# A graph attention stage: GpSimd's row numbers in tiles of their own, and waits moved in front of the clears

## The diff under test

SyncE loads each round's records twice: once into new tiles `index`, which GpSimd's gathers read, and once into `record`, which the other engines read as before. The new tiles are free as soon as VectorE has seen a round's rows arrive (`index_free`). In GpSimd's loop, the wait for the next quarter and the two loads of the block's bounds stand between the issue of a gather and the clear behind it, where before they stood between the clear and the wait for it; the two bounds are loaded behind columns 5 and 6 instead of both behind column 4; and one more clear and wait stand in front of the first gather of a round.

```diff
--- before.py
+++ after.py
@@ -713,6 +713,7 @@
                 return [phase.enter_context(nc.sbuf_tensor(f"a_{name}{s}", shape, dt)) for s in range(2)]
 
             record_loaded, rows_gathered, quarters_used = pair("record_loaded"), pair("rows_gathered"), pair("quarters_used")
+            index_loaded, index_free = pair("index_loaded"), pair("index_free")
             onehot_wide = pair("onehot_wide")
             onehot_ready, T_ready, T_copied, prepared = pair("onehot_ready"), pair("T_ready"), pair("T_copied"), pair("prepared")
             bias_ready, bias_turned, bias_copied = pair("bias_ready"), pair("bias_turned"), pair("bias_copied")
@@ -730,6 +731,7 @@
             pause_done = sem("a_pause_done")
 
             gathered0 = [t[:, :] for t in tiles("gathered", [P, T * TW])]
+            index = tiles("index", [P, T, REC], I32)
             onehot = tiles("onehot", [P, T, NB])
             onehot_bf, onehotT = tiles("onehot_bf", [P, T, P], BF16), tiles("onehotT", [NB, T, P], BF16)
             last_flag, reset, data = tiles("last_flag", [P, T]), tiles("reset", [P, HEADS, T]), tiles("data", [P, HEADS, T])
@@ -817,9 +819,11 @@
 
                 def load_records(s, at):
 
+                    part = edges[bass.ds(at, RE), :].rearrange("(p j) c -> p (j c)", j=T)
+                    sp.wait_ge(index_free[s], count_of(sp, rounds[s]) + 1)
+                    sp.dma_start(index[s][:, :, :].rearrange("p j c -> p (j c)"), part).then_inc(index_loaded[s], 16)
                     sp.wait_ge(ends_ready[s], count_of(sp, rounds[s]) + 1)
-                    sp.dma_start(record[s][:, :, :].rearrange("p j c -> p (j c)"),
-                                 edges[bass.ds(at, RE), :].rearrange("(p j) c -> p (j c)", j=T)).then_inc(record_loaded[s], 16)
+                    sp.dma_start(record[s][:, :, :].rearrange("p j c -> p (j c)"), part).then_inc(record_loaded[s], 16)
                     next_round(sp, rounds[s])
 
                 in_order_of_use(sp, load_records)
@@ -827,28 +831,32 @@
             @block.gpsimd
             def _(pool):
                 rounds = counters(pool, "pool_rounds")
-                def gather(s, beside=None):
-                    found = None
+                def gather(s, loads=()):
+                    found = []
                     before = count_of(pool, rounds[s])
-                    wait_apart(pool, record_loaded[s], before * 16 + 16, 16)
+                    wait_apart(pool, index_loaded[s], before * 16 + 16, 16)
                     wait_apart(pool, quarters_used[s], before * NQ + 1, 1)
+                    pool.memset(pause[:, :], 0.0).then_inc(pause_done, 1)
+                    pool.wait_ge(pause_done, 1)
                     for q, (j0, j1) in enumerate(QUARTERS):
                         for j in range(j0, j1):
                             pool.indirect_dma_start(
                                 out=gathered0[s][:, j * TW:(j + 1) * TW], out_offset=None, in_=table0,
-                                in_offset=bass.IndirectOffsetOnAxis(ap=record[s][:, j, 0:1], axis=0),
+                                in_offset=bass.IndirectOffsetOnAxis(ap=index[s][:, j, 0:1], axis=0),
                             ).then_inc(rows_gathered[s], 16)
+                            if j == j1 - 1 and q < NQ - 1:
+                                wait_apart(pool, quarters_used[s], before * NQ + q + 2, 1)
+                            if j in (5, 6) and loads:
+                                found.append(loads[j - 5]())
                             if j < T - 1:
                                 pool.memset(pause[:, :], 0.0).then_inc(pause_done, 1)
-                            if j == j1 - 1 and q < NQ - 1:
-                                wait_apart(pool, quarters_used[s], before * NQ + q + 2, 1)
-                            if j == QUARTERS[0][1] and beside is not None:
-                                found = beside()
-                            if j < T - 1:
-                                pool.wait_ge(pause_done, j + 1)
+                                pool.wait_ge(pause_done, j + 2)
                     pool.sem_clear(pause_done)
                     next_round(pool, rounds[s])
                     return found
+
+                def bounds(b):
+                    return [lambda e=e: pool.value_load(first_edge[0:1, bass.ds(b + e, 1)], min_val=0, max_val=E) for e in range(2)]
 
                 def further(s, found):
                     lo, hi = found
@@ -858,9 +866,9 @@
 
                 gather(0)
                 with pool.Fori(0, PAIRS - 1) as i:
-                    further(0, gather(1, lambda: edge_range(pool, 2 * i)))
-                    further(1, gather(0, lambda: edge_range(pool, 2 * i + 1)))
-                further(0, gather(1, lambda: edge_range(pool, BLOCKS - 2)))
+                    further(0, gather(1, bounds(2 * i)))
+                    further(1, gather(0, bounds(2 * i + 1)))
+                further(0, gather(1, bounds(BLOCKS - 2)))
                 further(1, edge_range(pool, BLOCKS - 1))
 
             @block.vector
@@ -876,6 +884,7 @@
                     dve.sem_inc(block_done[s], 1)
                     dve.sem_inc(weighted[s], NQ)
                     dve.sem_inc(ends_ready[s], 1)
+                    dve.sem_inc(index_free[s], 1)
                 order.step(dve.tensor_copy(identity_bf[:, :], identity[:, :]))
                 order.step(dve.tensor_copy(column_bf[:, :], column[:, :]))
 
```

## The program it belongs to

```python
h  = relu(layernorm(x))                        # x: 6250 x 256, 100000 edges sorted by dst
# first layer (attention over edges, all float32)
Q, K, V = h@Wq+bq, h@Wk+bk, h@Wv+bv            # 8 heads of 32
s  = sum(Q*K, per head) / sqrt(32)             # one score per node and head
src, dst = edges plus one self loop per node
alpha = leaky_relu(s[src] + s[dst], 0.2)
e  = exp(alpha - segment_max(alpha, dst)[dst])
attn = segment_sum(V[src] * e / segment_sum(e, dst)[dst], dst)
h  = batch_norm(h + attn@Wo + bo)
h  = batch_norm(h + relu(h@W1 + b1)@W2 + b2)
x  = x + h
# second layer: three graph convolutions, widths 256 -> 512 -> 512 -> 256
h  = relu(layernorm(x))
h  = relu(((1+eps1)*h + segment_sum(h[src], dst)) @ w1 + c1)
h  = relu(((1+eps2)*h + segment_sum(h[src], dst)) @ w2 + c2)
out = x + ((1+eps3)*h + segment_sum(h[src], dst)) @ w3 + c3
```

## The kernel as it stood

| what | value |
|---|---|
| median of 3 runs | 5017.15 us (5002.06 to 5043.5) |
| the profiled execution, its time and its span | 5040.07 us, 5038.3 us |
| TensorE busy (matmul) | 3871.3 us, 77% |
| GpSimd busy | 2487.9 us, 49% |
| VectorE busy | 2181.5 us, 43% |
| ScalarE busy | 1462.0 us, 29% |
| gathers of the attention stage (line 837), 850 of them | 808.2 us busy, 1024.5 us idle in front of them |
| granted TensorE clock over the span | 0.883 |

### Profiler output for the unedited kernel

One profiled execution on the slowest core, in us unless ns is written; L12 is line 12 of the kernel. 1 busy time (PEld: TensorE's weight loads), 2 busy tenths in 40 slices (PEclk: granted clock), 3 DMA queues, 4 the chain that ended last, 5 costly groups with the idle time before them and its releaser, 6 DMA issues. The chain is left out here.

```text
span 5038.3 us, 73976 instructions
## 1 busy us (share of the span) xinstructions
PE 3871.3 (77%) x17601; PEld 2522.2 (50%) x17602; DVE 2181.5 (43%) x7998; ACT 1462.0 (29%) x2768; POOL 2487.9 (49%) x3875
## 2 busy tenths in 40 slices
PE   1687656665666666697599999778888888889999
PEld 0222324444444444586477777534444444457777
DVE  3798766665666666535321211122222222222222
ACT  0698212222222222125344444200100101023333
POOL 5100016666666666303444444256666666645655
PEclk9999987777777777796699999889999999989999
DMA  3243223333333333105666666467777777656665
GB/s 98 118 169 158 58 63 93 90 92 84 88 92 90 89 92 92 51 0 139 188 203 182 187 188 203 138 189 210 209 213 209 210 210 213 192 166 193 204 190 171
DMA packets 346735, 733.98 MB, mean 146 GB/s; under 512 B 77407, under 2 KB 171229, under 8 KB 341985
## 3 DMA queue, kind: packets, MB, share of 16 engines
q0 software_dynamic: 176144, 461.72, 32.5%
q10 hardware_dynamic: 100178, 157.63, 10.0%
q1 hardware_dynamic: 70268, 113.00, 6.6%
HBM read 622.28 MB, written 109.84 MB: 145 GB/s over the span
## 5 line engine op out<-in xcount | busy, mean ns | idle before, releaser
L837 POOL DMA_INDIRECT a_gathered<-table,record x850 | 808.2, 951 | 1024.5 <-issue 689.6
L2174 POOL DMA_INDIRECT l_gathered<-table,record x782 | 760.0, 972 | 473.7 <-issue 284.4
L2363 PE MATMUL bank<-l_gathered,l_onehot 128*125 128x512 f32 x1564 | 774.1, 649 | 188.2 <-DMA l_gathered<-table,record 94.6
L1757 POOL DMA_INDIRECT l_gathered<-table,record x578 | 546.8, 946 | 338.7 <-issue 145.1
L2363 PEld LDWEIGHTS bank<-l_gathered,l_onehot 128*125 128x125 f32 x1564 | 312.5, 205 | 627.0 <-issue 475.9
L1182 PE MATMUL bank<-a_gathered,a_onehot 128*125 128x264 f32 x1700 | 548.0, 478 | 93.3 <-DVE a_gathered L986 89.9
L1871 ACT ACTIVATE l_part<-l_packed 128x1000 fp32r<-128x1000 bf16 (+1 forms) x396 | 413.5, 1071 | 567.4 <-PE bank L1946 294.7
L1182 PEld LDWEIGHTS bank<-a_gathered,a_onehot 128*125 128x125 f32 x1700 | 378.9, 234 | 190.1 <-issue 57.8
L1946 PE MATMUL bank<-rows_first,l_part 125*125 125x512 f32 x1650 | 405.9, 405 | 29.4 <-ACT l_part L1871 29.4
L1946 PE MATMUL bank<-rows_last,l_part 125*125 125x512 f32 x1650 | 395.9, 399 | 9.8 <-ACT l_part L1871 9.8
L556 PE MATMUL bank<-d_code_hot,d_low_hot 128*128 128x250 bf16 x875 | 289.8, 378 | 110.2 <-DVE d_code_hot L518 60.9
(11 more groups left out here) (278 smaller groups left out, 5354.6 us busy)
## 6 DMA issues: line engine op xcount, KB each, us to landing
l_packed<-adjacency ACTq DMA_DIRECT2D x265, 250.0 KB
adjacency<-d_stage SPq DMA_DIRECT2D x35, 1562.5 KB
l_packed<-adjacency ACTq DMA_DIRECT2D x132, 281.2 KB
l_gathered<-table,record POOLq DMA_INDIRECT x1360
a_gathered<-table,record POOLq DMA_INDIRECT x850
table<-rows_first POOLq DMA_DIRECT2D x50, 250.0 KB, 3.5
table<-l_work ACTq DMA_DIRECT2D x50, 250.0 KB
l_source_rows<-table ACTq DMA_DIRECT2D x50, 250.0 KB
```

The source lines that it names most:

```text
L837: pool.indirect_dma_start(out=gathered0[s][:, j * TW:(j + 1) * TW], out_offset=None, in_=table0, in_offset=bass.IndirectOffsetOnAxis(ap=re ...
L1757: pool.indirect_dma_start(out=gathered[g][:, j, :], out_offset=None, in_=table, in_offset=bass.IndirectOffsetOnAxis(ap=record[k.t][:, j, 0 ...
L2174: pool.indirect_dma_start(out=gathered[:, j * w:(j + 1) * w], out_offset=None, in_=table, in_offset=bass.IndirectOffsetOnAxis(ap=record[t] ...
L2363: last = pe.matmul(total[0:NB, 0:w], onehot[t][:, j, :], rows[:, j, :], start=False, stop=(j == T - 1), skip_group_check=True)
```

## On the chip

Slower: a run takes 2.1% more time than it did.

| what | before | after |
|---|---|---|
| median on the same chip, 10 runs each | 5026.65 us (5002.06 to 5047.29) | 5125.97 us (5100.08 to 5164.99) |
| ratio after / before, 95% interval | | 1.021 [1.0173, 1.0247] |
| span of the profiled execution | 5038.3 us | 5135.9 us |
| granted TensorE clock over the span | 0.883 | 0.879 |

The account below looks back on a forecast made before the run. Two close limits in the attention stage: GpSimd's gathers and the VectorE, TensorE, ScalarE chain. Net 1.6 us a block frees 80 us of GpSimd time, of which 45 to 50 us shows: 4972 us, range 4925 to 5030 us.

Parts of the forecast that it names:

- Register work hides behind a running gather: GpSimd's attention gathers: quarter waits and bound loads moved in front of the clears hide 3 x 0.53 + 0.40 = 2.0 us a block.
- The leading clear gives back 0.38 us a block: Start of a GpSimd round: the added clear with its wait costs 0.38 us, leaving net 1.6 us a block.
- The second load of the records moves nothing: Record loads: records already arrive a block early; one VectorE increment and 50 small loads cost little.
- What VectorE waits for rows comes back, 45 to 50 us: VectorE's row waits, 92.1 us in 26 cases: some 2 us off 24 of these is gained.
- The rest turns into longer waits of GpSimd for TensorE: What is left of the 80 us of GpSimd time becomes longer waits for TensorE's sums, 123.8 us before.
- the other limit: Attention stage: a block's chain VectorE, TensorE, ScalarE runs close to GpSimd's gathers; GpSimd waits 123.8 us for TensorE's sums.
- The way to a slower kernel that was named: Moved waits lose overlap with the clear: 0.38 us four or five times a block, 5080 us; chance of slower 0.10.

## Review

### Why the prediction was wrong

The kernel became slower by 2.1% (ratio 1.021, interval 1.0173 to 1.0247), where 4972 us, a gain of about 1%, was forecast. The main cause: the waits and loads that stood between GpSimd's clear and its next gather left pauses of about half a microsecond in the stream of gathers, and TensorE's results reached the other engines sooner with those pauses. With the gathers back to back at 1.33 us, VectorE read TensorE's selection of the segment maxima 3.9 us later in the mean of 50 blocks (7.89 us after its input in place of 4.00). The strongest evidence is a run that added only idle clears to the changed kernel, so that the gathers behind three of its columns stood 2.27 us apart: 5004.18 us, ratio 0.9919 [0.9888, 0.995] to the kernel before.

Step by step:

- **Register work hides behind a running gather.** Right. The distance behind the quarters' last columns fell from 1.88 and 1.86 us to 1.33 (columns 3 and 7), and the one behind column 4 from 1.74 to 1.34. Behind column 11 the pause became a wait for TensorE, 3.10 us from gather to gather.
- **The leading clear gives back 0.38 us a block.** Too small to matter either way: alone it took 5053.7 us against 5040.52, ratio 1.0022 [0.9996, 1.0048].
- **The second load of the records moves nothing.** Right: alone it took 5042.88 us against 5039.72, ratio 1.0 [0.9965, 1.0034].
- **What VectorE waits for rows comes back, 45 to 50 us.** The mechanism held, and the size was larger: this wait fell from 92.1 to 18.3 us, and the step from alpha to the next block's scores from 8.96 to 7.20 us, 88 us over 50 blocks.
- **The rest turns into longer waits of GpSimd for TensorE.** Those came, 123.8 to 211.5 us. But the step took for granted that the other limit, the chain of VectorE, TensorE and ScalarE, would be as long as before however densely GpSimd issued its gathers. This is the step that failed. The time from the segment ends to the selected maxima, in which VectorE waits for TensorE, went from 4.00 to 7.89 us, 194 us over 50 blocks. Less the 88 us and about 11 us of small changes in the other steps, that leaves 95 us; from the first block's scores to the last block's the trace gives 97.7 us more.
- **The way to a slower kernel that was named**, register work that does not run behind a gather, did not occur. The time went to that side, which had a chance of 0.10, by another way.

The trace of before had a sign of it, in the wait of VectorE for the alpha sums of TensorE (600 to 2150 us; us in total, times, longest):

```profile
DVE a_alpha L974 <- remote: 208.4, 49, 6.8
```

That is 4.2 us a block, although in the block looked at these 51 matmuls are recorded as done within 1.68 us. A wait for an engine whose own record is that short asks for a second look at when its result is really there; the prediction counted it into the length of the chain.

The clock is not the cause: the mean granted clock in the stage was 0.74 before and 0.72 after, and TensorE's busy time in the stage did not rise with it but fell, from 813.3 to 786.3 us.

What is shown and what is not: that the pauses are the cause is shown from both sides, by taking them away in the kernel before (the whole new order without the second load 1.023 [1.016, 1.03], the quarter waits moved alone 1.0206 [1.0159, 1.0252], the bound loads moved alone 1.0134 [1.01, 1.0168]) and by putting wide ones back. The parts do not add up to the whole; that a block has only so much slack with TensorE, and the first pauses lost use it up, is argued and was not tested. Short pauses did not bring the time back: with three of 0.31 us a round added the changed kernel took 5219.53 us, ratio 1.0327 [1.026, 1.0394], slower still. What in GpSimd's issuing, or in the many small transfers that it starts, delays TensorE's results is open. It is not the amount of data: with gathers of half a row each the changed kernel took 5190.09 us, ratio 1.0295 [1.0258, 1.0331], and the selection came as late (9.14 us in that step). Nor is it the loading of instructions, of which the traces record none between 1000 and 2000 us.

### What to carry to other kernels

An idle stretch on an engine off the critical path may be what another engine lives on: before packing a stream of indirect gathers more densely, look at whether the results of TensorE reach their readers in its gaps. Judge TensorE by when its readers start, not by its own records. If gathers must be dense, try pauses of more than one width: 0.94 us three times per 17 gathers was a gain here, 0.31 us three times was a loss.

### What the runs showed of the hardware

- TensorE's small matmuls (0.03 us each when they run freely, 51 in 1.68 us) could come one or a few at a time, about 0.7 us apart, while GpSimd issued a gather every 1.33 us; in the block shown of the kernel after, the last 33 went in 1.05 us once GpSimd had stopped.
- Results of TensorE can reach a reader long after its own record of them has ended: in the changed kernel VectorE waited for the last weighted sums of a block in 35 of 50 blocks and started a median 8.9 us behind their recorded end.
- The Trainium skill, page "SBUF — State Buffer", section "SBUF: two separate sides", says that a DMA cannot be slowed by a compute operation, nor the other way round, and that TensorE waits for no other engine at its port. As far as bytes go the run with half rows agrees: the gathers' share of the DMA engines fell from 29.3% to 17.2% and TensorE's results came no sooner. But under dense gathers they came later, 7.89 us against 4.00 for the same step, so in this kernel the measurement decides; that the delay arises at a port was not shown.
- A short pause did not do. Three pauses of 0.31 us made the changed kernel slower (5219.53 us, ratio 1.0327 [1.026, 1.0394]), three of 0.94 us made it faster than the kernel before (5004.18 us). Width and sum grew together, so which of the two counts, where between them the turn lies, and whether fewer, wider pauses would do better, was not tried.
- TensorE's results came through mostly in pauses, where these were wide. With three pauses of 0.94 us a round, all 48 of VectorE's longer waits for alpha (over 0.8 us) ended while GpSimd stood still between gathers over 1.55 us apart, which is 19% of the stage. In the kernel before, 18 of 49 did, in 23% of the stage, so a pause is not the only way through.
